# Reordered start of a four-layer transformer-like kernel: transfer order, two normalisations on ScalarE, and the order of the first product

**Profile.** One profiled execution on the slowest core, in us unless ns is written; L12 is line 12 of the kernel. 1 busy time (PEld: TensorE's weight loads), 2 busy tenths in 40 slices (PEclk: granted clock), 3 DMA queues, 4 the chain that ended last, 5 costly groups with the idle time before them and its releaser, 6 DMA issues.

```text
span 386.8 us, 4808 instructions
## 1 busy us (share of the span) xinstructions
PE 380.5 (98%) x1714; PEld 312.0 (81%) x1714; DVE 198.0 (51%) x310; ACT 171.2 (44%) x257; POOL 107.8 (28%) x78
## 2 busy tenths in 40 slices
PE   8899999999999999999999999999999999999996
PEld 7687887788888888888888888888888888888884
DVE  2764774365957566475433233585533332345522
ACT  4784645462254423544322432574333243454542
POOL 0584433744970999702000000500200000000000
PEclk9999999999999999999999999999999999999999
DMA  6964222100340222000000000000100000000101
GB/s 210 365 240 151 83 83 92 49 24 25 100 133 30 84 81 56 1 0 23 33 0 2 0 0 2 0 0 3 55 0 2 0 0 2 0 0 2 54 0 54
DMA packets 10600, 19.69 MB, mean 51 GB/s; under 512 B 3667, under 2 KB 4947, under 8 KB 10579
## 3 DMA queue, kind: packets, MB, share of 16 engines
q1 hardware_dynamic: 10432, 18.89, 14.7%
q10 hardware_dynamic: 146, 0.52, 0.4%
HBM read 17.31 MB, written 2.10 MB: 50 GB/s over the span
## 4 chain that ended last, share of the span: by engine, by line
PE 94%; DMA 2%; SPq 1%; DVE 1%; issue 1%; ACT 0%; DVEq 0%
PE ps L388 30%; PE ps L390 30%; PE ps L389 30%; DMA xs<-x 2%; DVE z L801 1%; PE ps L456 1%; PE ps L442 1%; PE ps L402 1%; SPq L240 0%; PE ps L488 0%; SPq L228 0%; PE ps L489 0%; PE ps L494 0%; SPq L225 0%; PE ps L431 0%
## 5 line engine op out<-in xcount | busy, mean ns | idle before, releaser
L851 DVE TENSOR_TENSOR hid<-ps,hid 128x512 f32<-128x512 f32 x64 | 44.2, 690 | 92.9 <-PE ps L390 82.6
L715 ACT ACTIVATE hh<-hid 128x512 fp32r<-128x512 f32 x64 | 40.4, 632 | 98.0 <-DVE hid L851 98.0
L859 DVE TENSOR_TENSOR hl<-hid,hh 128x512 fp32r<-128x512 f32 x64 | 55.3, 863 | 35.9 <-ACT hh L715 35.4
L711 ACT ACTIVATE hid<-ps 128x512 f32<-128x512 f32 x64 | 38.2, 596 | 53.5 <-PE ps L390 51.9
L953 DVE TENSOR_TENSOR hl<-hid,hh 128x512 fp32r<-128x512 f32 x32 | 23.3, 729 | 38.7 <-ACT hh L745 38.7
L388 PE MATMUL ps<-x1h,eh 128*128 128x512 f32 x96 | 37.6, 391 | 0.0
L738 ACT ACTIVATE hid<-ps,l3b 128x512 f32<-128x512 f32 x32 | 22.1, 690 | 34.8 <-PE ps L390 33.4
L390 PE MATMUL ps<-x1l,eh 128*128 128x512 f32 x96 | 37.4, 389 | 0.0
L388 PE MATMUL ps<-x1h,sh 128*128 128x512 f32 x96 | 37.3, 389 | 0.0
L389 PE MATMUL ps<-x1h,sl 128*128 128x512 f32 x96 | 37.3, 389 | 0.0
L390 PE MATMUL ps<-x1l,sh 128*128 128x512 f32 x96 | 37.3, 389 | 0.0
(11 more groups left out here) (135 smaller groups left out, 761.0 us busy)
## 6 DMA issues: line engine op xcount, KB each, us to landing
raw<-l_e SPq DMA_DIRECT2D x16, 384.0 KB, 3.0
raw<-l_s SPq DMA_DIRECT2D x8, 384.0 KB, 3.0
out<-xs SPq DMA_DIRECT2D x8, 256.0 KB, 2.1
raw<-l_w SPq DMA_DIRECT2D x8, 224.0 KB, 2.4
xs<-x SPq DMA_DIRECT2D x3, 512.0 KB, 5.5
z<-x_tok SPq DMA_DIRECT2D x3, 512.0 KB, 7.7
xs<-x ACTq DMA_DIRECT2D x1, 512.0 KB, 3.4
g0s<-g SPq DMA_DIRECT2D x1, 512.0 KB, 6.0
```

Of the source, the lines that this page charges most:

```text
L711: act.activation(hid[:, s % 2], up[s % 2][:, 0], ACT.Gelu_apprx_tanh).then_inc(l1_gelu, 1)
L715: act.activation(hh[:, slot(i, s)], hid[:, s % 2], ACT.Copy).then_inc(l1_hi, 1)
L851: dve.tensor_tensor(hid[:, s % 2], up[s % 2][:, 1], hid[:, s % 2], ALU.mult).then_inc(l1_mul, 1)
L859: dve.tensor_tensor(hl[:, slot(i, s)], hid[:, s % 2], hh[:, slot(i, s)].bitcast(F32), ALU.subtract).then_inc(l1_split, 1)
```

**Old kernel.**

| what | value |
|---|---|
| median of 3 runs | 388.57 us (388.28 to 388.84) |
| profiled execution, its own time | 389.63 us |
| its span in the profile | 386.8 us |
| TensorE (PE) busy | 380.5 us, 98% |
| VectorE (DVE) busy | 198.0 us, 51% |
| ScalarE (ACT) busy | 171.2 us, 44% |
| GpSimd (POOL) busy | 107.8 us, 28% |
| share of TensorE in the chain that ended last | 94% |
| share of DMA `xs<-x` in that chain | 2% |
| waits of TensorE in the first 40 us: `L402` for DMA `xs<-x` | 1.1 us, once |
| `L402` for DMA `l0c<-l_c` | 0.5 us, once |

**Computes.**

```python
x = x + L0(x)   # h = relu(x@W1[l]+b1[l]); y = x + h@W2[l]+b2[l]; layernorm(y)*gamma[l]+beta[l]
x = x + L1(x)   # gated FFN (256->1024->256): (gelu(x@Wi0)*(x@Wi1))@Wo,
                # once with the expert of the sequence, once shared; mixed by a gate
                # that is computed from the first token's two outputs
x = x + L2(x)   # x @ weight[s].T + bias[s]
x = x + L3(x)   # gelu(x@W1+b1) @ [W2 | We[s]] + [b2 | be[s]]
```

**Modification.** The second sequence's L0 constants are loaded in two transfers instead of one (first weights, gamma, beta and b1, 66.5 KB; later W2 and b2), and those waiting for W2 or b2 wait for the second. The `x` of chunk 2 (512 KB) is issued behind the first expert piece and ahead of the second (384 KB). In the layer norm of chunk 0, tiles 1 and 3 are normalised by ScalarE (`z = rs*y + shift`), with `shift = -mean*rs` made by VectorE; tiles 0 and 2 stay on VectorE. ScalarE makes the upper part of piece 1 behind the upper parts of chunk 0's values, not ahead of them. `first_up` does all four products of upper weights with upper values before the four with lower weights, so that it needs only the upper piece to start. One more warm-up matmul is run at the start.

```diff
-L0_PART = [slice(L0_W1, L0_B1 + 1), slice(L0_W1, L0_COLS)]
+L0_FIRST = slice(L0_W1, L0_B1 + 1)
+L0_REST = [slice(L0_W2, L0_W2 + D), slice(L0_W2_TWICE, L0_COLS)]
...
             load_l0(0, lid)
-            w2 = slice(L0_W2, L0_W2 + D)
-            sp.dma_start(l0c[:, 0, w2], ...).then_inc(w2_landed, 16)
+            load_w2(0, lid)
             load_x(1)
             sp.wait_ge(ids_landed, 16)
             tid = [read_id(TYP, l1_e.shape[0])]
             load_first(0)
+            lid = read_id(LANG + 1, l0_c.shape[0])
+            load_l0(1, lid)
+            load_x(2)
             load_first(1)
-            load_l0(1, read_id(LANG + 1, l0_c.shape[0]))
-            load_x(2)
+            load_w2(1, lid)
             load_first(2)
...
                 if c == 2:
-                    pe.wait_ge(l0_norm, NT)
+                    pe.wait_ge(l0_norm, TPB)
...
-                    pe.wait_ge(l0_norm, NT * c + n + 1)
+                    if c == 0:
+                        pe.wait_ge(first_norm if n % TPB else l0_norm, n // TPB + 1)
+                    else:
+                        pe.wait_ge(l0_norm, NT * (c - 1) + TPB + n + 1)
...
-            keep_busy(9)
+            keep_busy(10)
...
             def first_up():
-                pe.wait_ge(pieces_split, 1)
+                pe.wait_ge(hi_act, 1)
                 for k in range(KB):
                     pe.wait_ge(x1_hi, k + 1)
                     for half in range(2):
...
                         pe.matmul(up[0][:, half], eh[:, 0, at], x3h[:, k], start=(k == 0), stop=False)
+                pe.wait_ge(pieces_split, 1)
+                for k in range(KB):
+                    for half in range(2):
+                        at = slice((half * KB + k) * P, (half * KB + k + 1) * P)
                         pe.matmul(up[0][:, half], el[:, 0, at], x3h[:, k], start=False, stop=False)
...
+            def first_normalize(h):
+                n = h * TPB + 1
+                act.wait_ge(first_shift, h + 1)
+                act.activation(z[:, 0, n], l0_first[n], ACT.Identity, bias=shift[:, h:h + 1],
+                               scale=rs[:, 0, n:n + 1]).then_inc(first_norm, 1)
...
             first_deviation(1)
+            first_normalize(0)
             l0_relu_c(1, [0])
+            first_normalize(1)
             upper_half(0)
-            upper_half(1)
             for k in range(KB):
                 act.wait_ge(l0_x1, k + 1)
                 act.activation(x3h[:, k], xs[:, 0, k], ACT.Copy).then_inc(x1_hi, 1)
+            upper_half(1)
             l0_relu_c(1, [1])
             upper_half(2)
...
-                for n in range(h * TPB, (h + 1) * TPB):
-                    dve.tensor_scalar(z[:, 0, n], l0_first[n], mv[:, 0, n, 0:1], rs[:, 0, n:n + 1],
-                                      ALU.subtract, ALU.mult).then_inc(l0_norm, 1)
+                n = h * TPB
+                dve.scalar_tensor_tensor(shift[:, h:h + 1], mv[:, 0, n + 1, 0:1], -1.0, rs[:, 0, n + 1:n + 2],
+                                         ALU.mult, ALU.mult).then_inc(first_shift, 1)
+                dve.tensor_scalar(z[:, 0, n], l0_first[n], mv[:, 0, n, 0:1], rs[:, 0, n:n + 1],
+                                  ALU.subtract, ALU.mult).then_inc(l0_norm, 1)
```

More of the change, by code:

```diff
@@ L148, in build @@
             scrap = sb0("scrap", [P, 1])
+            shift = sb0("shift", [P, KB])
             warm = sb0("warm", [P, P])
@@ L170, in build @@
         const_landed = sem("const_landed")
-        w2_landed = sem("w2_landed")
+        w2_landed = [sem(f"w2_landed{b}") for b in range(NB)]
         ids_landed = sem("ids_landed")
@@ L181, in build @@
         first_a, first_x = sem("first_a"), sem("first_x")
+        first_shift, first_norm = sem("first_shift"), sem("first_norm")
         hi_act = sem("hi_act")
@@ L224, in load_l0, with load_w2 @@
             def load_l0(b, lid):
-                sp.dma_start(l0c[:, b, L0_PART[b]], l0_c[bass.ds(lid, 1), :, L0_PART[b]].rearrange("e p n -> (e p) n")).then_inc(l0_landed[b], 16)
+                sp.dma_start(l0c[:, b, L0_FIRST], l0_c[bass.ds(lid, 1), :, L0_FIRST].rearrange("e p n -> (e p) n")).then_inc(l0_landed[b], 16)
+            def load_w2(b, lid):
+                sp.dma_start(l0c[:, b, L0_REST[b]], l0_c[bass.ds(lid, 1), :, L0_REST[b]].rearrange("e p n -> (e p) n")).then_inc(w2_landed[b], 16)
             def read_id(n, count):
@@ L241, in _ @@
             load_l0(0, lid)
-            w2 = slice(L0_W2, L0_W2 + D)
-            sp.dma_start(l0c[:, 0, w2], l0_c[bass.ds(lid, 1), :, w2].rearrange("e p n -> (e p) n")).then_inc(w2_landed, 16)
+            load_w2(0, lid)
             load_x(1)
@@ L299, in add_b2 @@
                 pool.wait_ge(xt_landed[c], 16)
-                pool.wait_ge(l0_landed[1], 16)
+                pool.wait_ge(w2_landed[1], 16)
                 pool.tensor_tensor(z[:, c], z[:, c], l0c[:, 1:2, L0_B2:L0_B2 + D].to_broadcast([P, NT, D]),
@@ L439, in l0_adapted_pair @@
                 pe.wait_ge(l0_relu, KB * (c + 1))
+                pe.wait_ge(w2_landed[1], 16)
                 for n in (0, TPB, 1, TPB + 1):
@@ L471, in _ @@
             first_tokens(range(NT))
-            pe.wait_ge(w2_landed, 16)
+            pe.wait_ge(w2_landed[0], 16)
             first_adapted()
@@ L823, in _ @@
                 dve.wait_ge(l0_rs, h + 1)
-                for n in range(h * TPB, (h + 1) * TPB):
-                    dve.tensor_scalar(z[:, 0, n], l0_first[n], mv[:, 0, n, 0:1], rs[:, 0, n:n + 1],
-                                      ALU.subtract, ALU.mult).then_inc(l0_norm, 1)
+                n = h * TPB
+                dve.scalar_tensor_tensor(shift[:, h:h + 1], mv[:, 0, n + 1, 0:1], -1.0, rs[:, 0, n + 1:n + 2], ALU.mult,
+                                         ALU.mult).then_inc(first_shift, 1)
+                dve.tensor_scalar(z[:, 0, n], l0_first[n], mv[:, 0, n, 0:1], rs[:, 0, n:n + 1],
+                                  ALU.subtract, ALU.mult).then_inc(l0_norm, 1)
             l0_finish(0)
```

**Forecast.** TensorE never waits from about 15 us, so only an earlier start helps: at most 0.7 us from early x, less a 0.3 to 0.4 us slip and a brief wait, nets about 0.2 us: 388.4 us, 80% range 387.8 to 388.9.

**Outcome.** New time over old: 1.0025, so close to no change.

The changed kernel takes 389.62 us (median of 20 runs, 388.89 to 390.52), the kernel before 388.53 us (20 runs). The ratio is 1.0025, with a 95% interval from 1.0018 to 1.0032: slower by about 1 us. Measured once more beside the kernel before, on another chip, it is 389.28 against 388.88 us, ratio 1.0018 (1.0008 to 1.0027).

The account below looks back on a forecast made before the run.

Parts of the forecast that it names:

- The size of that delay: Ahead of L1: ScalarE's normalisation of tile 1 delays a relu, so the transposes behind and residual add slip 0.3 to 0.4 us.
- the gain from the early x: At L1's first product: without the wait for chunk 2's x, the upper values of chunk 0 limit; at most 0.7 us won.
- The early x itself: Transfer of chunk 2's x, moved ahead of 384 KB of expert and 256 KB of constants: lands about 2 us sooner.
- The second wait: In L1's first product: having started near 14.5 us, it waits once more, briefly, for the second half of the values; unpriced.
- ScalarE being late: After the start: ScalarE's table load and first gelu come about 1 us later, but TensorE reads it later; costs nothing.
- its strongest way to slower: First steps: ScalarE does not catch up, TensorE waits for gelus or pieces; 389.4 us; slower by over 0.2% had chance 0.06.

**Why the prediction was wrong.**

The prediction was 388.4 us, a gain of 0.2 us, as the sum of a wait taken away and a delay put in. Measured were 389.62 us, a loss of about 1 us in the first measurement and of 0.4 us in the second by the medians.

**The main cause is the normalisation on ScalarE.** It stands ahead of the relu of chunk 1, and TensorE, which runs in order, has the matmul that reads this relu ahead of the remaining transposes of chunk 0. With this part of the change alone the kernel before became slower: the median span was 387.5 instead of 386.8 us (nine spans from 387.2 to 388.9 us, against 386.4 to 387.3 us), the recorded ratio 1.0028 (1.0016 to 1.0040). With VectorE normalising again and nine warm-up matmuls, but the transfers and the first product as changed, the median span was 386.7 us and the ratio 1.0000 (0.9988 to 1.0012). From the start of the transposes of chunk 0's tokens to the residual add it takes 6.64 or 6.65 us in the five traces with the normalisation on ScalarE, and 6.22 or 6.23 us in the four without it.

Of the 0.7 us that the normalisation costs alone, 0.43 us is this delay. The rest is read from one trace and was not tested by itself: the lower parts of the values ended late there, at 17.61 us, and TensorE waited for them. The changed kernel makes the upper part of piece 1 later and has no such wait; it reached the second step of L1 11.85 us behind the transposes, where the kernel with the normalisation alone needed 12.13 us.

**The size of that delay was right.** The prediction gave 0.3 to 0.4 us; it is 0.43 us.

**The step that failed is the gain from the early x.** The prediction said that at most 0.7 us could be won there, the time from the first rounded half of the values (14.06 us) to the end of the product that reads x (14.76 us), and that 0.2 us would be left over after the delay. The wait was worth 0.5 us. The first product of L1 began at 14.69 us in the trace of before, not at 14.76 us, and without the wait it can begin only 0.13 us behind the rounded half: in the kernel before with one warm-up matmul more, where TensorE waited 0.3 us for x instead of 1.1 us, it began 7.79 us behind the transposes instead of 8.29 us. With the delay from ScalarE in place, nearly all of that is used up: 8.20 us. So the product starts 0.09 us earlier in the sum, not the 0.26 us (14.5 against 14.76 us) of the prediction. Putting the old transfer order back into the changed kernel shows it directly: the second step of L1 moved from 11.85 to 11.92 us behind the transposes, 0.07 us, though TensorE then waited 0.71 us for x.

Those 0.5 us also belong to an execution in which L0 started early. The x of chunk 2 lands at a time of its own (at 13.63 to 13.76 us in three of the four traces with the old order of transfers, at 13.07 us in the kernel before with one warm-up matmul more), while the rounded values follow the transposes. An estimate from these rows, for x landing at 13.63 us: it costs 14.69 - 7.79 - 6.40 = 0.5 us where the transposes start at 6.40 us, 0.3 us where they start at 6.61 us, and nothing from 6.9 us on. The delay from ScalarE is paid each time.

The early x itself landed 1.3 us sooner, not 2 us: it was issued at 7.23 us in both traces and took 5.1 instead of 6.40 us. That miss cost nothing, as the product that reads it began only at 13.99 us.

**The second wait was called brief and was not priced.** The first product starts when the first half of the rounded values is there, and its weight loads wait 0.3 us more for the second half: its four matmuls of upper parts take 1.30 us, and 1.20 us where x came late and both halves were there in time. With VectorE normalising, the changed kernel reached the second step of L1 11.45 us behind the transposes; the kernel before did in 11.30 us where the rounded values and not x held the first product. Of these 0.15 us, 0.13 us lie in the eight products with upper values (2.05 against 1.92 us). No kernel had the old order of the first product with the rest of the change, so that this order is the cause is argued from the two traces. In the changed kernel the 0.09 us of earlier start were gone by the second step of L1 (11.85 against 11.86 us). So even on the terms of the trace of before, the sum was 0, not 0.2 us.

**ScalarE being late did not cost more later.** The prediction said so, and its strongest way to slower was the opposite, that TensorE would wait for gelus and pieces. From the second step of L1 to the last matmul the two traces take 364.70 and 364.69 us. The time was near that rival's 389.4 us, but not by its way.

**The spread of the start was not thought of.** L0's first product took 1.08 us in three of the nine traces and 1.31 to 1.85 us in the other six, with kernels built on the one before and on the changed one in both groups; the changed kernel had 1.36 us in one execution and 1.85 us in another. In the two traces first compared (spans 386.8 and 387.8 us) it made 1.85 - 1.08 = 0.77 us of the difference of 1.0 us; the other 0.28 us is the product's later start, 5.66 instead of 5.38 us. Nothing shows that the transfers or the first product of the change have a part in this: with VectorE normalising and nine warm-up matmuls the spans cover the same range (386.4 to 387.3 us) as those of the kernel before (386.3 to 387.3 us). The typical loss has to be read from the many executions: a median span of 387.2 against 386.8 us in the second measurement, and of 387.05 us in the first, for which the spans of the kernel before are not on record.

What stays open: the medians of the times differ by 1.09 us in the first measurement, by 0.40 us in the second, and the spans account for no more than 0.4 us. The time outside the span varied from 1.75 to 3.97 us over all executions, and nothing in the traces says why, or whether the change has a hand in it. The part of the tenth warm-up matmul is not settled either: L0's first product starts at 5.59 or 5.66 us with ten when the warm-up ran slowly, at 5.40 to 5.57 us with nine, but the kernel before with ten was not slower (0.9992, 0.9981 to 1.0002; median span 386.9 us).

**What to carry to other kernels.**

Moving work to an idle engine is priced by what stands behind it in that engine's order, not by the engine's busy share. ScalarE was 44% busy, and yet 0.56 us of work ahead of one relu put 0.4 us on the path, since TensorE had the reader of that relu ahead of the work that mattered. And VectorE's normalisation, which was to be shortened, was not the limit: with all tiles on VectorE (and nine warm-up matmuls) the chain that ended last consists of TensorE's own instructions from 5.57 us to the residual add at 13.59 us, while with two tiles on ScalarE it runs through the normalisation and the relu.

A wait at the head of a kernel is worth only what is left when the next limit is put in its place, and this should be taken from more than one execution: here the wait for x was 1.1 us in one trace, of which 0.5 us was on the path, and 0.3 us in a trace that started L0 0.2 us later and had x 0.6 us earlier.

**What the runs showed of the hardware.**

By the lengths of its instructions, TensorE began at a lower rate, and when the higher one set in differed between executions of one kernel. The lengths of L0's products in the changed kernel, minimum, median and maximum in ns:

```profile
L409 PE MATMUL ps<-xs,l0c x32: 379/379/689, 5.7 to 67.3; 128*64 128x256 f32 x32
```

The 689 ns fall into the first product, whose eight instructions took 507 to 689 ns each and 1.85 us together, against 379 ns and 1.08 us later. It comes behind a warm-up of 20 instructions that ran from 1.09 us without a gap; in the trace of before the longest was 431 ns. The granted clock in the table of windows is 1.00, the level of 2.4 GHz, in all of these stretches, so that the early part ran at the lower level (1.2 GHz) is inferred from the lengths alone. The Trainium skill, page "TensorE: Matmul & The Clock Gate", section "What's actually happening", says that the clock starts at 1.2 GHz and rises with activity, and that the moment of the rise depends on where the first matmul falls in a count that the hardware keeps on its own. The traces agree that the moment varies, and do not show what sets it: the first product took 1.36 us in one execution of the changed kernel and 1.85 us in another.

VectorE's subtraction with two inputs in SBUF is held up by GpSimd's. `x3l` in the changed kernel, where GpSimd had nothing to do from 15.30 to 16.96 us:

```profile
L856 DVE TENSOR_TENSOR x3l<-xs,x3h x2: 691/692/692, 15.5 to 16.2; 128x512 fp32r<-128x512 f32 x2
```

And in the kernel before, where GpSimd was splitting pieces until 15.17 us:

```profile
L830 DVE TENSOR_TENSOR x3l<-xs,x3h x2: 680/1162/1644, 14.1 to 15.6; 128x512 fp32r<-128x512 f32 x2
```

The first of the two took 1.64 us instead of 0.69 us, and ended 0.54 us behind GpSimd's splitting (15.71 against 15.17 us). In the kernel before with ScalarE normalising it took 2.13 us, ended again 0.54 us behind GpSimd's (17.01 against 16.47 us), and reached the path. The Trainium skill, page "SBUF — State Buffer", section "Who interferes with whom", says that a VectorE instruction with two SBUF inputs contends with a GpSimd instruction that reads SBUF, and these traces agree. Making piece 1's upper part later, as the change does, took this away from `x3l`, 0.9 us for the two, but in the trace of before `x3l` was ready ahead of its readers, so nothing was won by it.
